# Clearing of the second attention's buffers, and its first six projections, moved into the stage before

## What was changed

`yg` of the join stage loses its own buffer and uses the first half of `pr`; the attention's buffers are allocated ahead of both stages. The join stage loads the first `wqkv`, clears seven buffers on GpSimd, and carries the six projections through a PSUM pair of its own: three after the transposes of chunk 3, three after those of chunk 5. ScalarE takes them in batches 2 and 3, ahead of the normalisation. The attention starts at its loop, once its constants have landed; ScalarE does one exponential on a spare column first.

```diff
@@ stage_merge0
-        yg, hn = sb("yg", [P, NT, D]), sb("hn1", [P, 2, TB, D])
+        yg, hn = g.pr[:, 0:2].rearrange("p a h (t d) -> p (a h t) d", d=D), sb("hn1", [P, 2, TB, D])
+        psp = ctx.enter_context(nc.psum_tensor("jpsp", [P, 2, QB], F32))
...
             for b in range(B):
                 sp.dma_start(yg[:, TB * b:TB * (b + 1), :], ...).then_inc(y_in[b], 16)
+                if b == 0:
+                    sp.dma_start(g.wqkv[:], g.src["wqkv1"][0]).then_inc(wqkv_in, 16)
+            sp.wait_ge(wqkv_in, 16)
+        @block.gpsimd
+        def _(pool):
+            nc.gpsimd.memset(g.vt[:, 1, :, :], 0.0).then_inc(zeroed, 1)
+            nc.gpsimd.memset(g.pT[0][:], 0.0).then_inc(zeroed, 1)
+            nc.gpsimd.memset(g.pT[1][:], 0.0).then_inc(zeroed, 1)
+            nc.gpsimd.memset(g.pr[:, 2:4, :, :], 0.0).then_inc(zeroed, 1)
+            nc.gpsimd.memset(g.yT[:], 0.0).then_inc(zeroed, 1)
+            nc.gpsimd.memset(g.cT[:], 0.0).then_inc(zeroed, 1)
+            nc.gpsimd.memset(g.wo1[:], 0.0).then_inc(zeroed, 1)
+            pool.wait_ge(zeroed, 7)
...
+            def take_projection(k):
+                act.wait_ge(projected, k + 1)
+                if k < 4:
+                    ins = nc.scalar.activation(g.qk[:, 0, k // 2, QB * (k % 2):QB * (k % 2 + 1)], psp[:, k % 2, :], ACT.Copy,
+                                               scale=float(HD1) ** -0.5 if k < 2 else 1.0)
+                else:
+                    dst = g.vt[:, 0, 4 * (k - 4):4 * (k - 3), :].rearrange("p t d -> p (t d)")
+                    ins = nc.scalar.activation(dst, psp[:, k % 2, :], ACT.Copy)
+                ins.then_inc(taken, 1)
...
                 if b >= 1:
                     take(2 * b - 2)
                     take(2 * b - 1)
+                if b >= 2:
+                    for k in range(3 * b - 6, 3 * b - 3):
+                        take_projection(k)
                 act.wait_ge(shifted, b + 1)
...
+            def project(k):
+                if k >= 2:
+                    pe.wait_ge(taken, k - 1)
+                if k < 4:
+                    last = nc.tensor.matmul(psp[:, k % 2, :], g.wqkv[:, k // 2, :], g.hT[:, QB * (k % 2):QB * (k % 2 + 1)],
+                                            start=True, stop=True)
+                else:
+                    for j in range(4):
+                        c = QB * (k - 4) + P * j
+                        last = nc.tensor.matmul(psp[:, k % 2, P * j:P * (j + 1)], g.hT[:, c:c + P], g.wqkv[:, 2, :],
+                                                start=True, stop=True)
+                last.then_inc(projected, 1)
...
                 last.then_inc(turned, 1)
+                if c == 3:
+                    pe.wait_ge(wqkv_in, 16)
+                    pe.wait_ge(moved, 2)
+                    for k in range(3):
+                        project(k)
+                if c == 5:
+                    for k in range(3, 6):
+                        project(k)
+                    pe.wait_ge(zeroed, 2)
+                    for lo in (0, HD1):
+                        last = nc.tensor.matmul(g.ps_o[lo:lo + HD1, :], g.vt[:, 1, 0, lo:lo + HD1], g.pT[0][:, 0, 0, :], start=True,
+                                                stop=False, skip_group_check=True)
+                    last.then_inc(o_cleared, 1)
+            pe.wait_ge(o_cleared, 1)
@@ stage_attention1
-            sp.dma_start(wqkv[:], g.src["wqkv1"][0]).then_inc(wqkv_in, 16)
...
-            pe.wait_ge(zeroed, ZERO)
...
-            pe.wait_ge(wqkv_in, 16)
-            for hh, lo in enumerate(LO):
-                nc.tensor.matmul(ps_o[lo:lo + HD1, :], ...)
-            for k in range(PRE):
-                if k:
-                    pe.wait_ge(side_done, k)
-                project(0, k).then_inc(side_mm, 1)
...
-            act.wait_ge(zeroed, ZERO)
-            for k in range(PRE):
-                act.wait_ge(side_mm, k + 1)
-                take_projection(0, k).then_inc(side_done, 1)
+            act.wait_ge(exped, EC)
+            nc.scalar.activation(credit[:, 11:12], credit[:, 0:1], ACT.Exp).then_inc(loaded, 1)
...
-            nc.gpsimd.memset(pT[1][:], 0.0).then_inc(zeroed, 1)
-            nc.gpsimd.memset(vt[:, 1, :, :], 0.0).then_inc(zeroed, 1)
-            pool.wait_ge(zeroed, ZERO)
...
-            nc.vector.memset(pr[:, 2:4, :, :], 0.0).then_inc(zeroed, 1)
-            nc.vector.memset(yT[:], 0.0).then_inc(zeroed, 1)
-            nc.vector.memset(cT[:], 0.0).then_inc(zeroed, 1)
-            nc.vector.memset(wo[:], 0.0).then_inc(zeroed, 1)
-            nc.vector.memset(pT[0][:], 0.0).then_inc(zeroed, 1)
```

More of the change, by code:

```diff
@@ L1134, in sb @@
             return ctx.enter_context(nc.sbuf_tensor(n, s, dt))
-        yg, hn = sb("yg", [P, NT, D]), sb("hn1", [P, 2, TB, D])
+        yg, hn = g.pr[:, 0:2].rearrange("p a h (t d) -> p (a h t) d", d=D), sb("hn1", [P, 2, TB, D])
         st, mv, sd = sb("jst", [P, NT, 6]), sb("jmv", [P, NT, 2]), sb("jsd", [P, 4, NT])
         psT = ctx.enter_context(nc.psum_tensor("jpsT", [P, 4, QB], F32))
-        gated, added, stats, aggr, veps, root, rinv, shifted, normed, turned, moved = sems(
-            nc, g, *["j_" + s for s in ("gated", "added", "stats", "aggr", "veps", "root", "rinv", "shifted", "normed", "turned", "moved")])
+        psp = ctx.enter_context(nc.psum_tensor("jpsp", [P, 2, QB], F32))
+        (gated, added, stats, aggr, veps, root, rinv, shifted, normed, turned, moved, wqkv_in, zeroed, projected, taken,
+         o_cleared) = sems(
+            nc, g, *["j_" + s for s in ("gated", "added", "stats", "aggr", "veps", "root", "rinv", "shifted", "normed", "turned",
+                                        "moved", "wqkv_in", "zeroed", "projected", "taken", "o_cleared")])
         y_in = sems(nc, g, *["j_y_in%d" % b for b in range(B)])
@@ L1276, in sb @@
             return ctx.enter_context(nc.sbuf_tensor(n, s, dt))
[L1277 to L1281, removed]
+        wqkv, wo, qk, vt, pr, pT, cT, yT = g.wqkv, g.wo1, g.qk, g.vt, g.pr, g.pT, g.cT, g.yT
         nb, rs, ri = sb("nb", [P, NP, 2]), sb("rs", [P, NP, 2]), sb("ri", [P, NP, 2])
-        cT = sb("cT", [P, 2, QB])
-        yT = sb("yT", [P, T])
         idm, msk = sb("idm", [P, 2, P], BF16), sb("msk", [P, 2, P], BF16)
-        credit = sb("a_credit", [P, 8])
+        credit = sb("a_credit", [P, 12])
         ps_s = ctx.enter_context(nc.psum_tensor("ps_s", [P, 2, 2, QB], F32))
         ps_t = ctx.enter_context(nc.psum_tensor("ps_t1", [P, 2, 4, P], F32))
-        ps_o = ctx.enter_context(nc.psum_tensor("ps_o", [P, QB], F32))
+        ps_o = g.ps_o
         ps_e = ctx.enter_context(nc.psum_tensor("ps_side", [P, QB], F32))
-        (const_in, wqkv_in, wo_in, zeroed, side_mm, side_done, score_mm, shift, exped, inverse, normed, turned, moved, moved_act,
+        (const_in, wqkv_in, wo_in, loaded, side_mm, side_done, score_mm, shift, exped, inverse, normed, turned, moved, moved_act,
          products, taken, scaled, turned_y, added) = sems(
-            nc, g, "a_const_in", "a_wqkv_in", "a_wo_in", "a_zeroed", "side_mm", "side_done", "score_mm", "shift", "a_exped",
+            nc, g, "a_const_in", "a_wqkv_in", "a_wo_in", "a_loaded", "side_mm", "side_done", "score_mm", "shift", "a_exped",
             "inverse", "normed", "a_turned", "a_moved", "a_moved_act", "a_products", "taken", "a_scaled", "turned_y", "a_added")
@@ L1296, in stage_attention1 @@
         PRE = 6
-        ZERO = 7
         EC, NC_, UC, MC, PC, KC = 6, 4, 4, 2, 2, 1
@@ L1342, in next_batch @@
                 if b == B - 1 and r == 1:
-                    pe.wait_ge(wqkv_in, i * 16 + 32)
+                    pe.wait_ge(wqkv_in, i * 16 + 16)
                 project(b + 1, SLOT[r]).then_inc(side_mm, 1)
@@ L1394, in value @@
                     last.then_inc(products, 1)
-            pe.wait_ge(wqkv_in, 16)
-            for hh, lo in enumerate(LO):
-                nc.tensor.matmul(ps_o[lo:lo + HD1, :], vt[:, 1, 0, lo:lo + HD1], pT[0][:, hh, 0, :], start=True, stop=False,
-                                 skip_group_check=True)
-            for k in range(PRE):
-                if k:
-                    pe.wait_ge(side_done, k)
-                project(0, k).then_inc(side_mm, 1)
             with pe.Fori(0, HP) as i:
@@ L1498, in _ @@
         def _(v):
-            nc.vector.memset(pr[:, 2:4, :, :], 0.0).then_inc(zeroed, 1)
-            nc.vector.memset(yT[:], 0.0).then_inc(zeroed, 1)
-            nc.vector.memset(cT[:], 0.0).then_inc(zeroed, 1)
-            nc.vector.memset(wo[:], 0.0).then_inc(zeroed, 1)
-            nc.vector.memset(pT[0][:], 0.0).then_inc(zeroed, 1)
-            for k, (done, count) in enumerate(((exped, EC), (normed, NC_), (turned, UC), (moved, MC), (moved_act, 2), (products, PC), (taken, KC))):
+            for k, (done, count) in enumerate(((exped, EC), (side_done, PRE), (side_mm, PRE), (normed, NC_), (turned, UC), (moved, MC),
+                                               (moved_act, 2), (products, PC), (taken, KC))):
```

(10 more changed lines are left out.)

## The program it belongs to

```python
x = x + gb * _L0_ffn_ref(h, ...)                 # the experts' rows, gated and added
...
h = _layernorm(x, axis=-1) * (1 + ca) + sa       # layer 1
x = x + ga * _L1_attn_ref(h, ...)

def _L1_attn_ref(x, wq, wk, wv, wo):             # 16 heads of 64, causal
    q = jnp.einsum('bsd,hed->bhse', x, wq)
    k = jnp.einsum('bsd,hed->bhse', x, wk)
    v = jnp.einsum('bsd,hed->bhse', x, wv)
    scores = jnp.einsum('bhse,bhte->bhst', q, k) / scale
    scores = jnp.where(causal_mask, NEG, scores)
    weights = jax.nn.softmax(scores, axis=-1)
    heads = jnp.einsum('bhst,bhte->bhse', weights, v)
    return concat @ wo.T
```

## Where the time went without the edit

| | |
|---|---|
| time of the profiled execution | 4914.89 us |
| its span | 4913.1 us |
| busy over the whole span | PE 87%, DVE 84%, ACT 72%, POOL 15% |
| first load of the join stage issued | 3291.26 us |
| last result of the join stage taken (`hT`, L1189) | 3326.52 + 0.78 us |
| clearing on GpSimd: `pT[1]`, `vt` | 6.92, 0.95 us |
| clearing on VectorE: `pr`, `yT`, `cT`, `wo`, `pT[0]` | 3.47, 3.47, 0.91, 0.17, 3.47 us |
| last of these ends, and TensorE starts | 3343.28, 3343.39 us |
| ScalarE's table load at its first exponential | 1.28 us |
| PE busy in 3400 to 3600 us, inside the attention's loop | 193.75 of 200 us |

### Its profile

One profiled execution on the slowest core, in us unless ns is written; L12 is line 12 of the kernel. 1 busy time (PEld: TensorE's weight loads), 2 busy tenths in 40 slices (PEclk: granted clock), 3 DMA queues, 4 the chain that ended last, 5 costly groups with the idle time before them and its releaser, 6 DMA issues. The chain is left out here.

```text
span 4913.1 us, 94904 instructions
## 1 busy us (share of the span) xinstructions
PE 4287.2 (87%) x31888; PEld 1819.2 (37%) x31888; DVE 4107.9 (84%) x4717; ACT 3556.0 (72%) x4519; POOL 748.0 (15%) x733
## 2 busy tenths in 40 slices
PE   4389999999999999999999998567999999999687
PEld 3223333333333333333333332344555555555454
DVE  6789999999999999999999999635666666666578
ACT  1199999999999999999999999223444444444221
POOL 1400000000000000000000000223444444444100
PEclk7599999999999999999999999688999999999788
DMA  3511111111111111111111111230000000000000
GB/s 112 160 35 32 37 37 37 31 32 37 37 37 32 31 37 37 37 33 30 37 37 37 33 30 25 83 100 4 4 3 3 2 4 4 3 3 3 1 9 22
DMA packets 95746, 160.98 MB, mean 33 GB/s; under 512 B 21025, under 2 KB 64046, under 8 KB 89042
## 3 DMA queue, kind: packets, MB, share of 16 engines
q1 hardware_dynamic: 93538, 154.67, 13.9%
q0 software_dynamic: 2048, 4.21, 0.2%
HBM read 123.07 MB, written 39.95 MB: 33 GB/s over the span
## 5 line engine op out<-in xcount | busy, mean ns | idle before, releaser
L599 ACT ACTIVATE wave<-ps_steps 128x1024 f32<-128x1024 f32 x2560 | 2489.0, 1460 | 20.7 <-PE ps_steps L555 20.7
L640 DVE SCALAR_TENSOR_TENSOR acc<-wave,acur,acc 128x2048 f32<-128x2048 f32 x1024 | 2408.0, 2352 | 53.7 <-ACT wave L599 17.6
L555 PE MATMUL ps_steps<-mrow,kneg 52*128 52x512 bf16 x5120 | 993.6, 385 | 66.4 <-ACT wave L599 50.9
L555 PE MATMUL ps_steps<-mrow,kst 52*128 52x512 bf16 x5120 | 972.3, 376 | 0.0
L555 PE MATMUL ps_steps<-qst,kneg 52*128 52x512 bf16 x5120 | 972.0, 376 | 0.0
L555 PE MATMUL ps_steps<-qst,kst 52*128 52x512 bf16 x5120 | 972.0, 376 | 0.0
L1474 ACT ACTIVATE pr<-ps_s,nb 128x640 f32<-128x640 f32 (+7 forms) x512 | 375.7, 738 | 547.8 <-DVE nb L1518 546.7
L1494 POOL TENSOR_TENSOR pr<-pr,ri 128x640 f32<-128x640 f32 (+7 forms) x512 | 577.7, 1146 | 664.4 <-DVE ri L1523 663.6
L1518 DVE TENSOR_REDUCE nb<-ps_s 128x1 f32<-128x640 f32 (+7 forms) x512 | 364.0, 752 | 373.5 <-PE ps_s L1360 373.5
L555 PEld LDWEIGHTS ps_steps<-mrow,kneg 52*128 52x128 bf16 x5120 | 245.7, 93 | 1058.8 <-ACT wave L599 1025.2
L587 ACT ACTIVATE wt<-acc 128x2048 f32<-128x2048 f32 x257 | 604.5, 2352 | 3.1 <-DVE acc L640 3.1
(11 more groups left out here) (244 smaller groups left out, 3074.7 us busy)
## 6 DMA issues: line engine op xcount, KB each, us to landing
qst<-qs SPq DMA_DIRECT2D x128, 240.0 KB
qst<-qs SPq DMA_DIRECT2D x128, 160.0 KB
qs<-qp SPq DMA_DIRECT2D x120, 128.0 KB, 2.3
qst<-qs SPq DMA_DIRECT2D x128, 80.0 KB
w<-in_w SPq DMA_DIRECT2D x32, 256.0 KB, 3.0
ks<-kp SPq DMA_DIRECT2D x48, 128.0 KB, 2.3
kst<-ks SPq DMA_DIRECT2D x128, 48.0 KB
kneg<-ks SPq DMA_DIRECT2D x128, 48.0 KB
```

The costliest lines, as they stand in the source:

```text
L555: last = nc.tensor.matmul(ps[:, slot[m], a, :], k, q, start=start, stop=stop, skip_group_check=True)
L599: nc.scalar.activation(wave[:, f, qh, :, :], ps[:, slot[m], :, :], ACT.Sin, scale=TURN).then_inc(sines, 1)
L640: nc.vector.scalar_tensor_tensor(out=total, in0=wave[:, f], scalar=acur[:, w, f:f + 1], in1=total, op0=ALU.mult, op1=ALU.add).then_inc(sum ...
```

## Measured

Change in run time: -0.32%.

The changed kernel takes 4900.61 us (median of 8 executions, 4893.72 to 4903.63), the kernel before 4915.98 us (median of 8, 4906.15 to 4920.66). The ratio is 0.9968, with a 95% interval of 0.9959 to 0.9977: some 15.7 us less, between 11.3 and 20.2. The profiled execution has a span of 4900.9 us.

What follows compares the result with a forecast made beforehand. The prediction took the attention's start to be bound by a serial 32.1 us set-up on empty engines. Its terms, -25.2 - 0.5 + 7.5 + 1 = -17.2 us of 4915.8, gave 4899 us, range 4891 to 4908.

Steps and rivals of the forecast that it cites:

- the attention's set-up: Before the attention's first scores: clearing and six projections leave the path, only constants' loading stays, 25.2 us less.
- an earlier table load: At the attention's start: the exponential's table, loaded earlier, gives 0.5 us more gain.
- the join stage: Join stage: ScalarE's projection takes ahead of batches 2 and 3 cost up to 9.8 us, taken as 7.5; clearing hidden.
- a cold TensorE at the loop's start: Attention's start: projections no longer run just ahead of it, so TensorE starts cold, costing about 1 us.
- should be hidden there: Join stage: GpSimd is idle there, so the clearing moved to it should be hidden.
- The prediction's rival: Join stage: GpSimd's clearing holds up VectorE some 17 us, projections cost 9.8; about 4917 us, no separate chance given.
- The projections' own share: Join stage: six projections at 2.08 us each delay the last take by 9.8 us, taken as 7.5 for a rising clock.
- The main term: Attention's set-up: the serial 32.1 us shrinks to some 6.9 us of constants' loading, 25.2 us less.

## Looking back

### Why the prediction was right

The forecast was 4899 us, from four terms: -25.2 for the attention's set-up, -0.5 for an earlier table load, +7.5 for the join stage and +1 for a cold TensorE at the loop's start, -17.2 us in all. The median came out at 4900.61 us, against 4915.98 before, inside the forecast range of 4891 to 4908, and the change by the ratio is 15.7 us (11.3 to 20.2).

The main cause of the gain is the serial set-up at the head of the attention. From the first constant's issue to the first score matmul it went from 32.08 us to 6.69: 25.4 us less, and what is left waits for the constants' load. 17.8 of these us are the stretch from TensorE's start to the first scores, and they hold what the lower clock cost in the one trace of before: with the clearing moved alone, the same clearing matmuls and six projections took 12.8 us, as the clock rose early there. Of the 25.4 us, 7.7 us were given back, as the join stage went from 36.04 to 43.72 us. The stretch from the join stage's first load to a fixed mark inside the attention's loop shows the net, 110.90 before against 92.68 us after, 18.2 us less. Each half is real by itself: with the clearing moved alone the stretch was 11.3 us shorter (total 4906.66 us), with the projections moved alone 11.9 us (total 4908.54 us, each against 4915.14 of the kernel before, with 95% intervals of the ratio that end below 1).

Point by point:

- The clearing and the projections leave the attention's set-up, and the scores start 6.9 us into it: 6.69 us measured. Right. The rows that this was worked out from, the last constant issued 4.4 us in and landing 2.0 us later, give 6.4 and not 6.9; the scores came 2.3 us after that issue.
- The join stage +7.5 us: +7.7 measured, but two errors offset each other. The prediction said that GpSimd's clearing "should be hidden there". It was not: two tensor_scalar instructions of VectorE, 0.17 us each before, took 1.48 and 0.64 us, each until the memset that ran beside it ended, and VectorE sets the pace of that stage. With the clearing moved alone the stage grew by 1.75 us; with the clearing left out of it the same instructions were back at 0.17 us; with two tensor inputs instead of one they took 0.17 us under the same memsets. The prediction's rival, that GpSimd's clearing holds up VectorE, had named this step and priced it at some 17 us; its size was 1.8.
- The projections' own share, forecast as all of the 7.5 us, was 5.9 in the changed kernel and 4.7 when they were moved alone. The 7.5 was the cost at the lower clock, 9.8 us, less an allowance for a clock that rises within the stretch. The mechanism was the one forecast: ScalarE takes them ahead of the normalisation. With the takes behind it, the normalisation of batch 2 started 26.17 us after the first load and not 29.17, and the stage ended 5.1 us earlier. What was mis-sized is a projection at 2.08 us, read where each ran by itself. The first three took 4.78 us together and not 6.24: following each other at the lower clock (0.50, which is 1.2 GHz), the two halves of a projection began every 0.86 us, which is 1.7 us a projection, and the granted clock rose during the third, at about 3319.9. It was back at 0.50 from about 3323 to 3330, under the other three.
- A cold TensorE at the loop's start, +1 us, and the exponential's table loaded earlier, -0.5: the first step of the loop took 5.27 us against 5.80, so the two together were -0.5 us. The +1 failed on its premise, that the kernel before starts the loop warm. Its granted clock was still 0.50 until 3365, some 4 us after its first scores; after the change it rose 3.0 us after them. A cold start does cost: with the clearing moved alone, the clock at 1.00 throughout, the step took 4.39 us, but the kernel before paid for it as well. A gain from the table can't be read: the step follows the clock, 5.03 us where it rose 2.5 us after the first scores (projections moved alone) and 5.95 where it rose 4.6 us after (takes behind the normalisation), with the table loaded early in both.

The main term and its mechanism held. That the join stage's term came so near was luck: it adds up from a hold that was put at nothing and projections that were put too high. By the rows the four terms come to -18.2 us, where the forecast had -17.2.

By these rows the whole should be 18.2 us less, and the ratio gives 15.7 with an interval that holds both. The two profiled executions differ by 12.2 us; 5.3 us of what is missing lie in code behind the mark that the change left alone. The other kernels fall short in the same way: the median total fell by 8.5 us where the stretch fell by 11.3 (clearing alone), by 6.6 where it fell by 11.9 (projections alone), and by 15.3 where it fell by 22.7 (takes behind the normalisation). In all five traces of kernels with the buffers in their new place the code from the mark to the output's stores took longer than in the trace before, by 2.2 to 5.3 us. So the change may cost some microseconds there, or the one trace of before may have been a fast one behind the mark and, by its late clock, a slow one ahead of it; which, was not settled.

### What to carry to other kernels

Set-up between two stages is worth its full length when the engines are empty there, but where it lands it is charged by its place in an engine's order: here 5.1 of the 25.4 us were given back where takes stood ahead of the work that feeds the next step. Before moving memsets to an idle GpSimd, look for tensor_scalar instructions of VectorE in the stage that receives them, and for how long each memset is. A change of some 15 us in 4900 is sized by a stretch between two fixed marks around it rather than by two spans, but the stretch of one trace holds the timing of TensorE's clock, 5.0 us here, so it wants more than one trace and the medians of the totals beside it.

### What the runs showed of the hardware

A tensor_scalar on VectorE with 8 elements per partition waited for the end of a GpSimd memset: 1.48 us under one of 6.93 us, 0.64 us under one of 3.51 us, 0.17 us with none. The scalar_tensor_tensor, tensor_tensor and batch-norm instructions beside the same memsets kept their times (2.19, 1.23 and 1.64 us, against 2.19, 1.22 and 1.64 before). One tensor input alone is not what makes an instruction wait: the batch-norm instructions have one, and so has the reciprocal of the same 8 elements, which took 0.20 us under a memset and 0.20 before. Nor did VectorE's own memset wait in the kernel before, 3.47 us with one of GpSimd running all through it and 3.47 with none. The Trainium skill, "SBUF — State Buffer", section "SBUF: two separate sides", says that VectorE's two-port modes and GpSimd share one port pair as an exclusive lock, held for a whole instruction, and that an instruction with two SBUF inputs contends only with a GpSimd operation that reads SBUF. By that rule a memset holds up a tensor_scalar in a two-port mode and not an instruction with two inputs; the traces agree, 1.48 against 0.17 us, though no run shows which mode the tensor_scalar was in.

TensorE's clock rose at very different times under the same work. The clearing matmuls and six projections one by one, 2.08 us of matmul in every 2.76 us, stayed at 0.50 for over 20 us in the kernel before. With the clearing moved alone the same sequence was at 1.00 some 3 us after its start and stayed there, though TensorE was then busy only 5.38 of 8 us. That made 5.0 us between its start and the first scores. What decided it was not tested. The Trainium skill, "TensorE: Matmul & The Clock Gate", Part 1, says that the point of the rise depends on where the first matmul lands in a window that runs freely; one trace of each kernel cannot show that.
